# Graph-network layer with layer norm: x fetched by upper half and low bytes, centring ahead of the sums, bytes cast on VectorE, finished rows scaled on GpSimd

### What does this kernel compute?

```python
x_i, x_j = x[dst], x[src]
tmp = concatenate([x_i, x_j, edge_attr], axis=1)      # 48 + 48 + 32 = 128
h   = relu(tmp @ W1 + b1)                             # 128 hidden
msg = h @ W2 + b2                                     # 48
y   = x + segment_sum(msg, dst, num_segments=100000)
out = (y - mean(y)) / sqrt(var(y) + 1e-5)             # over the 48 numbers of a node
```

### What does the change do?

x is fetched in two matmuls instead of three: its upper half as bfloat16, and its two low bytes, cast to bfloat16 numbers of 0 to 255; ScalarE writes the halves and the bytes back into their places in the float32 words. VectorE casts the bytes (one instruction per super, 864 numbers per partition). W2 and b2 are centred once, so the summed messages have no mean; x alone is totalled and centred, and then the sums are added to it from PSUM. The identity matmuls of x fall away, and so do the two subtractions that split x. The scaling of the finished rows moves from VectorE to GpSimd, between the gathers. The offsets shrink from up to 7 to up to 3 turns, and all engines' programs are unrolled (before, those of TensorE and ScalarE had a loop in the middle). x is loaded for two supers in one transfer.

```diff
-AHEAD = 3
-X_AHEAD = 2
-PEELED = 2
+AHEAD = 4
+X_AHEAD = 4
+STORE = 4
 PARTS = 3
+PIECES = 2
+CAST_SLOTS = 4
 GROUP = 3
 GROUPS_FIRST = 2
-LEAD = 14
+LEAD = 10
...
+        w2_mean = sb("w2_mean", [P, 1])
+        w2c = sb("w2c", [HID, D])
+        b2_mean = sb("b2_mean", [P, 1])
+        b2c = sb("b2c", [P, D])
...
-        x_rest = sb("x_rest", [P, BODY, SD])
-        x_low = sb("x_low", [P, BODY, SD], BF16)
+        x_bytes = sb("x_bytes", [P, CAST_SLOTS, SD * PIECES], BF16)
...
-        x_in = [sem(f"x_in{s}") for s in range(BODY)]
+        x_in = [sem(f"x_in{s}") for s in range(BODY // PAIR)]
...
-                    sp.wait_ge(sum_done, g - BODY + 1)
-                sp.dma_start(sbuf_rows(xs, g, v), dram_rows(x, g)).then_inc(x_in[v], 16)
+                    sp.wait_ge(summed, g + supers - BODY)
+                sp.dma_start(sbuf_rows(xs, g, v, supers), dram_rows(x, g, supers)).then_inc(x_in[v // PAIR], 16)
...
-            turns = ((-AHEAD - STORE_AHEAD - ATTR_AHEAD, new_attributes), (-AHEAD - STORE_AHEAD, store_rows), (-AHEAD, load_edges), (-X_AHEAD, load_nodes), (8 + PAIR, store))
+            turns = ((-AHEAD - STORE_AHEAD - ATTR_AHEAD, new_attributes), (-AHEAD - STORE_AHEAD, store_rows), (-AHEAD, load_edges),
+                     (-X_AHEAD, load_nodes), (STORE + PAIR, store))
...
+            def scale(g):
+                n, blocks, jj = shape_of(g)
+                v, m = g % BODY, blocks * jj
+                pool.wait_ge(rstd_ready, g + 1)
+                y = by_node(ys, g, v)
+                pool.tensor_tensor(y, y, rstd[0:n, v % SMALL, 0:m].unsqueeze(2).broadcast_to([n, m, D]), ALU.mult).then_inc(normed, 1)
             pool.wait_ge(src_placed, 1)
             gathered = 0
             for g in range(NS):
-                if g > 0:
-                    pool.wait_ge(sum_done, g)
                 for gathered in range(gathered, tiles_for(g + LEAD)):
                     gather_xsrc(gathered)
                 gathered = tiles_for(g + LEAD)
+                scale(g)
...
+            def fetch_xdst(g, r, v):
+                n, blocks, jj = shape_of(g)
+                high, low = upper_half(flat_of(xs, g, v)), x_bytes[0:n, g % CAST_SLOTS, :]
+                pe.wait_ge(x_cast, g + 1)
+                pe.wait_ge(onehot_t_ready, first_block(g) + blocks)
+                for k in range(blocks):
+                    for j in range(jj):
+                        m, selected = k * jj + j, onehot_t[0:n, g % SMALL, k, j * P:(j + 1) * P]
+                        pe.matmul(xdst_ps[:, k * D:(k + 1) * D], selected, high[:, m * D:(m + 1) * D],
+                                  start=(k == 0 and j == 0), stop=False)
+                        first = SUPER * D + k * D * PIECES
+                        last = pe.matmul(xdst_ps[:, first:first + D * PIECES], selected, low[:, m * D * PIECES:(m + 1) * D * PIECES],
+                                         start=False, stop=(k == blocks - 1 and j == jj - 1))
+                last.then_inc(xdst_done, 1)
+            def sums(g, r, v):
...
-            def add_nodes(g, v, i):
-                n, blocks, jj = shape_of(g)
-                part = (upper_half(flat_of(xs, g, v)), upper_half(flat_of(x_rest, g, v)), flat_of(x_low, g, v))[i]
-                if i == 0 and after(g, SMALL):
-                    pe.wait_ge(centred, g - SMALL + 1)
-                pe.matmul(sum_ps[v % SMALL][0:n, 0:blocks * jj * D], ident_b[0:n, 0:n], part, start=(i == 0), stop=False)
...
+                    last = pe.matmul(msg_ps[:, k * D:(k + 1) * D], hid_t[:, v % SMALL, k * P:(k + 1) * P], w2c[:, :],
+                                     start=False, stop=(k == blocks - 1))
...
-            walk(pe, ((2, turn_cat), (0, turn_onehots), (5, sums), (2, hidden), (0, turn_last_onehot), (1, fetch_xdst),
-                      (3, messages)))
+            walk(((0, fetch_xdst), (2, sums), (0, turn_cat), (-1, turn_onehots), (1, messages), (-1, turn_last_onehot),
+                  (0, hidden)))
...
-                act.activation(cat[:, v, 0:blocks, 0:D], xdst_ps[:, 0:blocks * D].rearrange("p (b d) -> p b d", d=D),
+                row = cat[:, v, 0:blocks, 0:D]
+                first = SUPER * D
+                act.activation(row.bitcast(BF16)[:, :, 1::2], xdst_ps[:, 0:blocks * D].rearrange("p (b d) -> p b d", d=D), ACT.Copy)
+                act.activation(row.bitcast(U8).rearrange("p b (d c) -> p b d c", c=4)[:, :, :, 0:PIECES],
+                               xdst_ps[:, first:first + blocks * D * PIECES].rearrange("p (b d c) -> p b d c", d=D, c=PIECES),
                                ACT.Copy).then_inc(xdst_placed, 1)
...
-            walk(act, ((2, copy_cat), (4, copy_msg), (0, copy_onehots), (7, root), (6, square), (0, copy_last_onehot), (2, relu),
-                       (1, place_xdst)))
+            walk(((1, relu), (0, place_xdst), (3, square), (0, copy_cat), (-1, copy_onehots), (1, copy_msg), (-1, copy_last_onehot),
+                  (3, root)))
...
+            note(dve.tensor_reduce(w2_mean[:, :], w2[:, :], AX_X, ALU.add))
+            note(dve.tensor_scalar(w2_mean[:, :], w2_mean[:, :], 1.0 / D, None, ALU.mult))
+            note(dve.tensor_scalar(w2c[:, :], w2[:, :], w2_mean[:, 0:1], None, ALU.subtract))
...
-            def total_sum(g, r, v):
-                n, blocks, jj = shape_of(g)
+            def total_x(g, r, v):
+                n, blocks, jj = shape_of(g)
+                dve.wait_ge(x_in[v // PAIR], x_landed(g))
+                dve.tensor_reduce(total[0:n, v % SMALL, 0:blocks * jj], by_node(xs, g, v), AX_X, ALU.add).then_inc(totalled, 1)
+            def centre(g, r, v):
+                n, blocks, jj = shape_of(g)
+                m = blocks * jj
+                dve.wait_ge(totalled, g + 1)
+                if g >= BODY:
+                    dve.wait_ge(y_out[v // PAIR], 16 * r)
+                dve.scalar_tensor_tensor(out=by_node(ys, g, v),
+                                         in0=total[0:n, v % SMALL, 0:m].unsqueeze(2).broadcast_to([n, m, D]),
+                                         scalar=-1.0 / D, in1=by_node(xs, g, v), op0=ALU.mult, op1=ALU.add).then_inc(centred, 1)
+            def add_sums(g, r, v):
                 dve.wait_ge(sum_done, g + 1)
-                dve.tensor_reduce(total[0:n, v % SMALL, 0:blocks * jj], sums_of(g, v % SMALL), AX_X, ALU.add).then_inc(totalled, 1)
-            def centre(g, r, v):
-                n, blocks, jj = shape_of(g)
-                t, m = v % SMALL, blocks * jj
-                dve.wait_ge(totalled, g + 1)
-                if after(g, BODY):
-                    dve.wait_ge(y_out[v // PAIR], 16 * r)
-                dve.scalar_tensor_tensor(out=by_node(ys, g, v), in0=total[0:n, t, 0:m].unsqueeze(2).broadcast_to([n, m, D]),
-                                         scalar=-1.0 / D, in1=sums_of(g, t), op0=ALU.mult, op1=ALU.add).then_inc(centred, 1)
+                dve.wait_ge(centred, g + 1)
+                dve.tensor_tensor(by_node(ys, g, v), sums_of(g, v % SMALL), by_node(ys, g, v), ALU.add).then_inc(summed, 1)
...
-            def less_high_x(g, r, v):
-                dve.wait_ge(x_in[v], 16 * (r + 1))
-                dve.tensor_tensor(flat_of(x_rest, g, v), flat_of(xs, g, v), upper_half(flat_of(xs, g, v)),
-                                  ALU.subtract).then_inc(x_rest_ready, 1)
-            def less_middle_x(g, r, v):
-                dve.wait_ge(x_rest_ready, g + 1)
-                dve.tensor_tensor(flat_of(x_low, g, v), flat_of(x_rest, g, v), upper_half(flat_of(x_rest, g, v)),
-                                  ALU.subtract).then_inc(x_split, 1)
...
-            def scale(g, r, v):
-                n, blocks, jj = shape_of(g)
-                t, m = v % SMALL, blocks * jj
-                dve.wait_ge(rstd_ready, g + 1)
-                y = by_node(ys, g, v)
-                dve.tensor_tensor(y, y, rstd[0:n, t, 0:m].unsqueeze(2).broadcast_to([n, m, D]), ALU.mult).then_inc(normed, 1)
-            walk(dve, ((6, total_sum), (7, total_squares), (6, centre), (-1, less_high_x), (-1, less_middle_x),
-                       (4, less_high_msg), (-1, make_onehot), (7, invert), (4, less_middle_msg), (7, scale)), looped=False)
+            def cast_bytes(g, r, v):
+                n, blocks, jj = shape_of(g)
+                m = blocks * jj * D
+                dve.wait_ge(x_in[v // PAIR], x_landed(g))
+                if g >= CAST_SLOTS:
+                    dve.wait_ge(xdst_done, g - CAST_SLOTS + 1)
+                low = flat_of(xs, g, v).bitcast(U8).rearrange("p (m c) -> p m c", c=4)[:, :, 0:PIECES]
+                dve.tensor_copy(x_bytes[0:n, g % CAST_SLOTS, 0:m * PIECES].rearrange("p (m c) -> p m c", c=PIECES),
+                                low).then_inc(x_cast, 1)
+            walk(((2, add_sums), (0, total_x), (3, total_squares), (0, centre), (1, less_high_msg), (-2, first_onehot),
+                  (1, less_middle_msg), (-2, second_onehot), (3, invert), (-2, third_onehot), (-1, cast_bytes)))
```

(130 more changed lines are left out.)

4 lines of the change are left out of this document (2 added, 2 removed).

### Where does the old version spend its time?

One profiled execution on the slowest core, in us unless ns is written; L12 is line 12 of the kernel. 1 busy time (PEld: TensorE's weight loads), 2 busy tenths in 40 slices (PEclk: granted clock), 3 DMA queues, 4 the chain that ended last, 5 costly groups with the idle time before them and its releaser, 6 DMA issues.

```text
span 430.8 us, 18117 instructions
## 1 busy us (share of the span) xinstructions
PE 385.9 (90%) x6802; PEld 327.4 (76%) x6802; DVE 397.4 (92%) x1112; ACT 292.3 (68%) x791; POOL 191.0 (44%) x210
## 2 busy tenths in 40 slices
PE   3018799999999999999999999999999999999991
PEld 2006698888888888888888888888888888888881
DVE  6723699999999999999999999999999999999996
ACT  1015477777777777777777777777777777777762
POOL 6777775544545445355454544444545442000000
PEclk9999899999999999999999999999999999999995
DMA  6546879687878879978877878778886785754123
GB/s 128 101 64 109 160 148 185 135 169 159 161 176 189 173 152 218 188 151 193 185 157 163 195 171 174 164 156 193 169 178 143 182 191 124 161 125 138 48 84 103
DMA packets 165602, 66.39 MB, mean 154 GB/s; under 512 B 95213, under 2 KB 165554, under 8 KB 165554
## 3 DMA queue, kind: packets, MB, share of 16 engines
q1 hardware_dynamic: 154362, 59.62, 61.8%
q0 software_dynamic: 6272, 4.83, 7.5%
q10 hardware_dynamic: 4920, 1.38, 1.4%
HBM read 38.46 MB, written 27.33 MB: 153 GB/s over the span
## 4 chain that ended last, share of the span: by engine, by line
DVE 74%; issue 12%; DMA 4%; SPq 4%; POOL 3%; PE 2%; ACT 1%; DVEq 0%; ACTq 0%
DVE onehot L1194 13%; DVE ys L1228 11%; DVE total L1161 10%; DVE ys L1170 10%; DVE x_rest L1200 10%; DVE sq_total L1212 10%; DVE msg_rest L1177 5%; POOL rows L839 3%; DVE rstd L1220 2%; DMA edge_table<-rows 2%; DVE msg_low L1184 2%; SPq L762 1%; SPq L780 1%; DVE x_low L1205 1%; DMA xs<-in_x_dram 1%
## 5 line engine op out<-in xcount | busy, mean ns | idle before, releaser
L839 POOL DMA_INDIRECT rows<-in_x_dram,src_cols x196 | 188.4, 961 | 168.9 <-PE bank L943 127.9
L1021 ACT ACTIVATE onehot_t<-bank 128x384 bf16<-128x384 bf16 (+1 forms) x261 | 117.9, 494 | 32.6 <-PE bank L903 30.9
L903 PEld LDWEIGHTS bank<-ident_b,onehot 128*128 128x128 bf16 (+1 forms) x782 | 53.1, 99 | 67.4 <-issue 40.0
L903 PE MATMUL bank<-ident_b,onehot 128*128 128x128 bf16 (+1 forms) x782 | 74.5, 224 | 21.6 <-DVE onehot L1194 20.9
L982 PEld LDWEIGHTS bank<-w,hid_t 128*128 128x128 f32 x522 | 91.6, 189 | 0.5
L1009 ACT ACTIVATE cat_t<-bank 128x384 f32<-128x384 f32 (+1 forms) x88 | 42.9, 487 | 61.5 <-PE bank L897 60.8
L982 PE MATMUL bank<-w,hid_t 128*128 128x48 f32 x522 | 82.4, 240 | 0.0
L951 PE MATMUL bank<-cat_t,w 128*128 128x384 f32 (+1 forms) x176 | 79.3, 533 | 0.2 <-ACT cat_t L1009 0.2
L1194 DVE TENSOR_SCALAR onehot<-node_of,cat 128x384 bf16<-128x384 f16 x260 | 67.5, 315 | 10.9 <-DMA cat<-edge_table 10.8
L963 PE MATMUL bank<-xs,onehot_t 128*128 128x48 bf16 (+1 forms) x782 | 70.1, 185 | 0.0
L963 PE MATMUL bank<-x_rest,onehot_t 128*128 128x48 bf16 (+1 forms) x782 | 69.7, 184 | 0.0
(11 more groups left out here) (103 smaller groups left out, 792.9 us busy)
## 6 DMA issues: line engine op xcount, KB each, us to landing
out_dram<-ys SPq DMA_DIRECT2D x43, 432.0 KB, 4.2
xs<-in_x_dram SPq DMA_DIRECT2D x82, 216.0 KB, 3.2
cat<-edge_table SPq DMA_DIRECT2D x261, 40.5 KB
edge_table<-rows SPq DMA_DIRECT2D x65, 121.5 KB
rows<-in_x_dram,src_cols POOLq DMA_INDIRECT x196
rows<-in_edge_attr_dram SPq DMA_DIRECT2D x28, 96.0 KB
xs<-in_x_dram ACTq DMA_DIRECT2D x4, 216.0 KB, 6.5
rows<-in_edge_attr_dram ACTq DMA_DIRECT2D x1, 384.0 KB, 4.3
```

The source lines that it names most:

```text
L839: pool.indirect_dma_start(rows[:, t, 0:D], None, x[:, :], bass.IndirectOffsetOnAxis(ap=src_cols[:, t:t + 1], axis=0)).then_inc(xsrc_in[s], 16)
L903: last = pe.transpose(onehot_ps[k % 2][0:n, j * P:(j + 1) * P], onehot[:, v, k, j * n:(j + 1) * n], ident_b[:, :])
L1021: act.activation(onehot_t[0:n, v % SMALL, k, 0:jj * P], onehot_ps[k % 2][0:n, 0:jj * P], ACT.Copy).then_inc(onehot_t_ready, 1)
```

### How fast was the old version?

| | |
|---|---|
| time, median of 3 | 431.7 us |
| span of the profiled execution | 430.8 us |
| PE (TensorE matmul) busy | 385.9 us, 90% |
| PEld (weight load) busy | 327.4 us, 76% |
| DVE (VectorE) busy | 397.4 us, 92% |
| ACT (ScalarE) busy | 292.3 us, 68% |
| POOL (GpSimd) busy | 191.0 us, 44% |
| chain of waits that ended last | DVE 74%, issue 12%, DMA 4% |
| moved by DMA | 66.39 MB, 154 GB/s on average |

### Did it help?

Slower: a run takes 22.4% more time than it did.

The kernel after the change takes 528.8 us (median of four runs, 528.35 to 531.07), the kernel before 431.9 us beside it (431.67 to 433.23). The ratio is 1.224, with a 95% interval of 1.221 to 1.226.

A forecast was written before the change was run, and what follows sets the result against it. VectorE bounds, busy 99.21 of 100 us; a super falls from 4.41 to about 3.9 us plus 0.2 us of waits, about 4.1 us, saving 26 us over some 85 supers, plus a few us of drain: 403 us, range 386 to 425.

The forecast's parts named there:

- VectorE bounds the kernel before: Between 200 and 300 us VectorE is busy 99.21 us, with TensorE close behind at 98.77 us and ScalarE at 75.91.
- The price of VectorE's work: VectorE per super: instructions of 1.56 us go, an addition of 0.52 us and the cast come; about 3.9 us.
- the faster rate: VectorE's cast runs at the one-hots' rate per number, about 0.55 us; at the float32 rate 0.97 us.
- Short waits between the stages: Body, per super: waits of 0.2 us on top of about 3.9 us of work, so about 4.1 us.
- GpSimd's scaling fits beside the gathers: GpSimd, per super: some 2.2 gathers of 961 ns leave room for the scaling, estimated at about 1 us.
- The strongest way to the other side: Slow cast, GpSimd and VectorE blocking each other 0.3 us, late stores and gathers: 4.6 us a super, about 445 us; slower 0.08.
- Distances between stages, stores and gathers: Pipeline drains in 3 turns instead of 7, worth a few us; on the slower side, late scaling delays stores and gathers.
- the size of the gain: Whole kernel: 26 us saved over some 85 supers, plus a few us of drain, less about 1 us of setup.

### Why the forecast of 403 us was wrong

The forecast was 403 us, faster, and the kernel takes 528.8 us.

**VectorE bounds the kernel before.** Right: between 200 and 300 us it was 99.21 us busy.

**The price of VectorE's work: 3.9 us a super instead of 4.41 us, with the cast at the faster rate.** Right. The cast of 864 numbers took 0.60 us, as long as a float32 instruction with two inputs takes for 432, and the whole turn 3.86 us. The forecast's prices for it were loosely worked out: from the start-to-start times it quotes, 864 numbers come to 1.04 us at the float32 rate and 0.59 us at that of the one-hots, not 0.97 and 0.55 us. The sum doesn't hang on it. The Trainium skill, "VectorE: DVE Perf Modes", section "What auto-detection actually checks", says that an instruction with a single source takes the mode of two elements a cycle where source and destination are in SBUF and their outermost dimensions are both even or equal; the cast's time, 0.60 us for twice the numbers, agrees.

**Short waits between the stages, 0.2 us a super.** This is the step that failed. It took three engines, each with work for less than 4.1 us, as able to overlap, and never followed who waits for whom around one turn. VectorE's turn ended with the cast for the next super (offset -1, last in the order), TensorE's next turn began with the fetch that needs this cast (offset 0, first) and had the sums behind it, and VectorE's next turn began with the addition of these sums. So the turns ran one after the other: 3.86 us of VectorE and 1.57 us in which it waited for TensorE's fetch and sums, 5.43 us a super. Over the run these waits came to 1.59 us a super, where the forecast had 0.2 us for all waits. Against 4.41 us that is 1.02 us over 88 supers, 90 of the 97 us. In the kernel before, the parts of x were made two turns ahead of the fetch, and between 60 and 410 us neither did TensorE wait for them nor VectorE for the sums. With the cast alone moved one turn earlier the kernel took 445.7 us instead of 528.8. That is the main cause, and the number that shows it: this order of the cast cost 83 of the 97 us.

**GpSimd's scaling fits beside the gathers.** Right in that GpSimd was idle for 153.8 us ahead of its scaling. It took 1.34 us instead of the 1 us estimated. The strongest way to the other side that the forecast named, VectorE and GpSimd holding each other up, isn't what made the kernel slower: VectorE's instructions have their usual durations, and the scaling given back to VectorE made the kernel slower still, 644.2 us in one run (5.9 us a super where the clock was 1.00, the rest with a lower clock). It shows once the waits are gone. With the cast a turn earlier and the gathers 14 supers ahead the centring took 860 ns instead of 600, and a super took VectorE 4.17 us (200 us for 48) without a wait, against 3.86 us in the kernel after: 0.3 us, the price that the forecast gave it. There GpSimd had no room left: with 2.25 gathers of 1.21 us, 0.24 us ahead of each, and 0.93 us of scaling a super its work came to 4.2 us, where the forecast's 961 ns and 1 us make 3.1 us. The Trainium skill, "SBUF — State Buffer", section "SBUF: two separate sides", says that a VectorE instruction with two inputs in SBUF and a GpSimd instruction that reads SBUF exclude each other for their whole length. The subtraction of 1.21 us beside a scaling, with two inputs in SBUF, agrees in its length and in its end 0.17 us after the scaling's; the Trainium skill has the first to start keep the way in that section, and here the subtraction is recorded as started 0.11 us before the scaling.

**Distances between stages, stores and gathers.** The forecast counted the shorter distances as a gain at the end, a few microseconds. Behind the last first-layer matmul, with three turns left instead of five, the drain got 2.0 us longer. What it said of stores and gathers being held back was true, but in second place: behind the ring of the cast there was a second limit. The gathers, now set to 10 supers ahead instead of 14, came late (the share of their place behind the scaling, which the forecast named, no run shows); SyncE's queue stood on them, the stores of the finished rows left late, and the centring, now early, waited for its slot. With the cast a turn earlier, setting 14 supers again took the kernel from 445.7 to 417.1 us. Twelve slots for the finished rows instead of eight took it to 421.5 us.

**What the size of the gain would have been.** With both waits gone the kernel took 417.1 us, 17 us faster than the kernel before on the same chip (434.1 us), where the forecast had 29. From the first first-layer matmul to the last, a super took 4.21 us on average, against 4.37 us in the kernel before: 14 us in all, where the forecast had 26, from 4.41 us (one turn, a little above that mean) to 4.1. What lies ahead of the first such matmul was 3.4 us shorter and the drain 1.9 us longer. That a super came within 0.1 us of the forecast is partly luck: the 0.3 us on top of VectorE's 3.9 are longer instructions beside GpSimd's, not short waits.

Not settled: how much each engine's lengthening contributes to the 4.2 us, and why TensorE's clock fell so far only in the kernel with the change's order of the cast and the scaling on VectorE.

### What carries over to other kernels?

When a change moves a producer, write down for one turn which engine's last work feeds which engine's first, and go round until back at the start; if the ring closes within one turn, a turn can't be shorter than the sum of the engines' work in it, however idle each of them is. Making the cast one turn earlier used only a slot that was there, and was worth 83 us of 529. Earlier centring and fewer supers of lead each spend slack of a queue shared by loads and stores: see what stands in front of a store there, not only how many slots the rows have.

### What did the runs show of the hardware?

TensorE's granted clock fell in a kernel in which it was a little less busy, 72.3 us of 100 between 200 and 300 us against 74.5 us in the kernel after. With the scaling alone given back to VectorE the clock was 0.81 over the run. From 249.7 to 256.6 us it was 0.77, a mixture of its two levels of 1.2 and 2.4 GHz; ahead of that turn TensorE had waited 1.9 us for the cast, as long as it ever did in 200 us (56.2 us of such waits in all). Ahead of the next turn it had waited 1.9 us as well, and there the clock was 1.00. The same 27 matmuls of the sums took 1.08 us in the slow turn and 0.69 us in the next. The kernel after waited likewise (50.7 us in 200, 1.5 us at most) and kept 0.98 in the body: ten of its turns had a clock of 0.82 to 0.90 and took 5.7 to 6.3 us, against 5.4 us on average at 1.00.

A byte cast of 864 numbers took VectorE 602 ns, no longer than a float32 addition of 432 (602 ns). GpSimd's scaling of 128 x 432 took 0.92 us (median) in the kernel with the gathers 14 supers ahead, and 1.38 us where it started with VectorE's cast, as in the kernel after (253.51 and 253.52 us). Which of VectorE's instructions got longer differed between runs, both with the cast a turn earlier: with the gathers 14 supers ahead it was the centring (860 ns, the cast 597), with twelve slots and the gathers 10 ahead it was the cast (760 ns, the centring 621).
